# Attention stage: order of the vector engine's small work, place of four projections, and the shape of two turns on TensorE

### What is the reference?

```python
def _attn_level(x, w_qkv, b_qkv):
    qkv = (x @ w_qkv + b_qkv).reshape(B, T, 3, H, hd)
    q, k, v = ...                       # B = 8, T = 1024, H = 8, hd = 16
    scores = jnp.einsum('bhtd,bhsd->bhts', q, k) * D ** (-0.5)
    attn = jax.nn.softmax(scores, axis=-1)
    entropy = jnp.mean(-jnp.sum(attn * jnp.log(attn), axis=-1) / max_ent)
    out = jnp.einsum('bhts,bhsd->bhtd', attn, v)
    return out, entropy

def _fractal(x, w_qkv, b_qkv, depth):
    out, entropy = _attn_level(x, w_qkv, b_qkv)
    if depth < MAX_DEPTH:
        return out + (entropy < 0.8) * _fractal(out, w_qkv, b_qkv, depth + 1)
    return out
```

### Which lines change?

Four things are changed. `finish` and `half_done` are divided: `outputs` reads the turned outputs, scales them and frees `misc`; `row_sums` reduces the products and stores the sums, in step 2 of the next slot (second half) or in step 12 (first half). `split_max`, which splits the maxima into three bf16 parts, goes from step 1 to step 3, and `join_keys` from step 11 to 14. The projections `t4` to `t7` go from steps 2, 3, 5, 7 of the slots with p = 2 to steps 9 and 13 there and 4 and 6 of the slots with p = 3; GpSimd's copies `values(0)` and `values(1)` follow them to p = 3, between `room_of` and `squares`. The outputs are turned by eight products of 64 output rows and 66 columns in place of four transposes of 128 x 128, and the maxima by a product with an f32 result in place of a bf16 transpose.

```diff
--- before.py
+++ after.py
@@ -567,6 +567,7 @@
 AROWS = KROWS + SPLITS
 VW = 64
 V_AT, K_AT, ONE_AT, ONES = 0, HD, 2 * HD, 2 * HD
+OW = 2 * HD + 1
 GROUPS = 32
 NEAR = 2.0
 SEEN_WIDTH = 32
@@ -591,7 +592,7 @@
     return start if start < SLOTS else None
 
 
-TM_AT = {1: {9: 0, 13: 1, 14: 2, 15: 3}, 2: {2: 4, 3: 5, 5: 6, 7: 7}}
+TM_AT = {1: {9: 0, 13: 1, 14: 2, 15: 3}, 2: {9: 4, 13: 5}, 3: {4: 6, 6: 7}}
 
 
 def uses_at(s, i):
@@ -677,7 +678,6 @@
         scoreT = ctx.enter_context(nc.psum_tensor("s2_scoreT", [P, 2, HALF], F32))
         psV = ctx.enter_context(nc.psum_tensor("s2_psV", [P, HALF], F32))
         misc = ctx.enter_context(nc.psum_tensor("s2_misc", [P, HALF], F32))
-        misc_bf = misc[:, :].bitcast(BF16)
 
         consts_in = sem("consts_in")
         preset = sem("preset2")
@@ -930,16 +930,18 @@
                         wait_apart(pool, misc_free, done + 1 + BEGIN, preset)
                         values(2)
                         values(3)
-                    if with_max(s):
+                    if p == 3 and not last:
+                        room_of(s + 1, level)
+                        wait_apart(pool, misc_free, use(level, s, "t7") + 1 + BEGIN, preset)
+                        values(0)
+                        values(1)
+                        squares(s + 1, level)
+                    elif with_max(s):
                         squares(s + 1, level)
                         room_of(s + 1, level)
                     if p == 0 and not last:
                         pool.drain()
                         stage(level, b + 1)
-                    if p == 2 and not last:
-                        wait_apart(pool, misc_free, use(level, s, "t7") + 1 + BEGIN, preset)
-                        values(0)
-                        values(1)
                     if start is not None:
                         split(level * PROJECTIONS + (start // 2 + 1))
                     if s > 0:
@@ -1021,17 +1023,17 @@
 
                 def copy_max(count):
                     dve.wait_ge(misc_full, count)
-                    dve.tensor_copy(mT[:, :], misc_bf[0:SPLITS * 2 * TPB, 0:P]).then_inc(misc_free, 1)
+                    dve.tensor_copy(mT[:, :], misc[0:SPLITS * 2 * TPB, 0:P]).then_inc(misc_free, 1)
 
                 def add_bias(j, count):
                     dve.wait_ge(misc_full, count)
                     dve.tensor_tensor(qkv[:, j, :], misc[:, 0:3 * D], b_tm[:, :], ALU.add).then_inc(misc_free, 1)
 
-                def finish(p, th, b, count):
+                def outputs(p, th, b, count):
 
                     n = TPB // 2
                     dve.wait_ge(misc_full, count)
-                    o = misc[:, :].rearrange("p (t h c) -> p t h c", t=n, h=2)
+                    o = misc[:, 0:n * 2 * OW].rearrange("p (t h c) -> p t h c", t=n, h=2)
                     z = o[:, :, :, ONE_AT]
                     dve.reciprocal(rz[:, th, :, :], z)
                     dve.tensor_copy(zs[:, :, th * n:(th + 1) * n].rearrange("p h t -> p t h"), z)
@@ -1042,14 +1044,14 @@
                     dve.tensor_tensor(x.rearrange("p t (h c) -> p t h c", h=2), o[:, :, :, V_AT:V_AT + HD],
                                       rz[:, th, :, :].rearrange("p t (h o) -> p t h o", o=1).broadcast_to([P, n, 2, HD]),
                                       ALU.mult).then_inc(misc_free, 1)
-                    dve.tensor_reduce(dots[:, :, th * n:(th + 1) * n].rearrange("p h t -> p t h"), prod[:, :, :, :],
-                                      AX.X, ALU.add)
-                    dve.drain()
+
+                def row_sums(p, th, b):
+
+                    n = TPB // 2
                     d = dots[:, :, th * n:(th + 1) * n].rearrange("p h t -> p t h")
+                    dve.tensor_reduce(d, prod[:, :, :, :], AX.X, ALU.add)
+                    dve.drain()
                     dve.tensor_tensor(d, d, rz[:, th, :, :], ALU.mult)
-
-                def half_done(p, th, b, count):
-                    finish(p, th, b, count)
                     if th == 1:
                         dve.drain()
                         dve.tensor_copy(all_z[:, bass.ds(b * PAIRS + p, 1), :].rearrange("p o n -> p (o n)"),
@@ -1068,7 +1070,7 @@
                         for name in uses_at(s, i):
                             count = use(level, s, name) + 1
                             if name == "p1":
-                                half_done((s - 1) % PAIRS, 1, (s - 1) // PAIRS, count)
+                                outputs((s - 1) % PAIRS, 1, (s - 1) // PAIRS, count)
                             elif name == "m":
 
                                 dve.wait_ge(m_in[p], fill(level, s) * (16 * N_M))
@@ -1079,14 +1081,21 @@
                                     dve.wait_ge(v_ready, level * SLOTS + (b * PAIRS + 4))
                                 add_bias(int(name[1]), count)
                             elif name == "o0":
-                                half_done(p, 0, b, count)
+                                outputs(p, 0, b, count)
                             elif name == "o1":
-                                half_done(p, 1, b, count)
+                                outputs(p, 1, b, count)
+                                dve.drain()
+                                row_sums(p, 1, b)
+                                dve.drain()
                         if i == 1 and with_max(s):
-
                             join_groups(s + 1)
+                        if i == 2 and s > 0:
+                            row_sums((s - 1) % PAIRS, 1, (s - 1) // PAIRS)
+                        if i == 3 and with_max(s):
                             split_max((p + 1) % PAIRS, s + 1)
-                        if i == 11 and with_max(s):
+                        if i == 12:
+                            row_sums(p, 0, b)
+                        if i == 14 and with_max(s):
                             join_keys(s + 1, level)
 
                 def bound_lows(level):
@@ -1309,8 +1318,8 @@
                 def turn_max(count, ready):
                     pe.wait_ge(m_ready, ready)
                     wait_apart(pe, misc_free, count + BEGIN, preset)
-                    pe.transpose(misc_bf[0:SPLITS * 2 * TPB, 0:P], mparts[:, :, :].rearrange("p s n -> p (s n)"),
-                                 ident_bf[:, :]).then_inc(misc_full, 1)
+                    pe.matmul(misc[0:SPLITS * 2 * TPB, 0:P], mparts[:, :, :].rearrange("p s n -> p (s n)"), ident_bf[:, :],
+                              start=True, stop=True).then_inc(misc_full, 1)
 
                 def scores_again(level):
 
@@ -1351,11 +1360,15 @@
                                          start=(t == 0), stop=(t == TPB - 1))
                     last.then_inc(pv_done, 1)
 
+                used = ident[:, :].rearrange("p (h c) -> p h c", h=2)[:, :, 0:OW]
+
                 def turn_out(th, count, copied):
                     pe.wait_ge(out_copied, copied + BEGIN)
                     pe.wait_ge(misc_free, count + BEGIN)
                     for j in range(TPB // 2):
-                        last = pe.transpose(misc[:, bass.ts(j, P)], oT[:, th, bass.ts(j, P)], ident[:, :])
+                        for c in range(2):
+                            last = pe.matmul(misc[c * TILE:(c + 1) * TILE, j * 2 * OW:(j + 1) * 2 * OW],
+                                             oT[:, th, bass.ts(2 * j + c, TILE)], used, start=True, stop=True)
                     last.then_inc(misc_full, 1)
 
                 def first_scores(s, level, done=None):
```

More of the change, by code:

```diff
@@ L1044, in finish @@
                                       ALU.mult).then_inc(misc_free, 1)
-                    dve.tensor_reduce(dots[:, :, th * n:(th + 1) * n].rearrange("p h t -> p t h"), prod[:, :, :, :],
-                                      AX.X, ALU.add)
+                def row_sums(p, th, b):
+                    n = TPB // 2
+                    d = dots[:, :, th * n:(th + 1) * n].rearrange("p h t -> p t h")
+                    dve.tensor_reduce(d, prod[:, :, :, :], AX.X, ALU.add)
                     dve.drain()
-                    d = dots[:, :, th * n:(th + 1) * n].rearrange("p h t -> p t h")
                     dve.tensor_tensor(d, d, rz[:, th, :, :], ALU.mult)
-                def half_done(p, th, b, count):
-                    finish(p, th, b, count)
                     if th == 1:
```

### What did one profiled run look like?

How to read it: one execution, slowest core, us unless ns; L and a number is a source line. 1 busy time by engine, 2 the same in 40 slices (tenths; PEclk the granted TensorE clock), 3 DMA queues, 4 the chain that set the end, 5 groups by cost and what they waited for, 6 DMA issues and landing times. The chain is left out here.

```text
span 3495.1 us, 54825 instructions
## 1 busy us (share of the span) xinstructions
PE 2715.0 (78%) x15830; PEld 1191.2 (34%) x15837; DVE 2356.8 (67%) x4505; ACT 1630.7 (47%) x2841; POOL 1255.4 (36%) x1940
## 2 busy tenths in 40 slices
PE   3767655999989999999779999999999995553452
PEld 1333321333333333333213333333333332442231
DVE  5888855776767777777267776767777772787224
ACT  2544421555655555555515555556555554332110
POOL 4354413233323342332133232333333421355573
PEclk8888775999999999999869999999999997776675
DMA  1500001001011010110010010010100100000336
GB/s 59 169 7 11 6 0 59 26 33 41 16 49 36 29 47 25 41 38 20 3 55 32 25 47 31 35 38 19 50 34 29 47 11 7 18 13 9 93 98 166
DMA packets 138035, 137.21 MB, mean 39 GB/s; under 512 B 39611, under 2 KB 104153, under 8 KB 137728
## 3 DMA queue, kind: packets, MB, share of 16 engines
q1 hardware_dynamic: 127488, 122.28, 10.7%
q0 software_dynamic: 10240, 11.25, 1.1%
HBM read 79.44 MB, written 63.05 MB: 41 GB/s over the span
## 5 line engine op out<-in xcount | busy, mean ns | idle before, releaser
L1232 ACT ACTIVATE s_pt<-s_scoreT 128x512 f32<-128x512 f32 x2048 | 1111.1, 596 | 843.8 <-PE s_scoreT L1343 696.6
L993 DVE TENSOR_REDUCE s_mg<-s_score 128x32 f32<-128x1024 f32 x1024 | 1241.1, 1222 | 357.0 <-PE s_score L1305 334.8
L1350 PE MATMUL s_psV<-s_pt,s_v_aug 128*64 128x512 f32 x4096 | 1071.0, 600 | 1.3 <-ACT s_oT L1216 0.9
L1305 PE MATMUL s_score<-s_ka,s_qa 96*64 96x512 bf16 x4096 | 650.8, 396 | 103.2 <-DVE s_mg L993 71.1
L1343 PE MATMUL s_scoreT<-s_qa,s_ka 99*64 99x512 bf16 x4096 | 649.1, 387 | 47.1 <-ACT s_pt L1232 38.0
L896 POOL TENSOR_TENSOR s_mg<-s_mg,s_mx 128x512 f32<-128x512 f32 x64 | 67.0, 1047 | 1149.5 <-DVE s_mx L1000 1149.5
L1343 PEld LDWEIGHTS s_scoreT<-s_qa,s_ka 99*64 99x64 bf16 x4096 | 226.7, 110 | 622.5 <-ACT s_pt L1232 459.4
L1350 PEld LDWEIGHTS s_psV<-s_pt,s_v_aug 128*64 128x64 f32 x4096 | 292.9, 137 | 186.7 <-ACT s_oT L1216 18.0
L1305 PEld LDWEIGHTS s_score<-s_ka,s_qa 96*64 96x64 bf16 x4096 | 234.9, 112 | 345.8 <-DVE s_mg L993 135.7
L1601 POOL DMA_INDIRECT slot_x<-s_rows,s_slot_b x128 | 127.8, 999 | 118.8 <-DVE s_slot_b L1719 79.5
L1914 POOL DMA_INDIRECT pair_y<-s_ye,s_xe x128 | 125.1, 977 | 71.5 <-issue 37.6
(11 more groups left out here) (267 smaller groups left out, 3378.5 us busy)
## 6 DMA issues: line engine op xcount, KB each, us to landing
parts_dram<-s_parts SPq DMA_DIRECT2D x32, 768.0 KB, 3.3
s_ka<-parts_dram SPq DMA_DIRECT2D x128, 96.0 KB
s_qa<-parts_dram SPq DMA_DIRECT2D x128, 96.0 KB
slot_x<-s_empty SPq DMA_DIRECT2D x16, 516.0 KB, 7.0
s_xe<-slot_x SPq DMA_DIRECT2D x32, 258.0 KB, 2.7
pair_y<-s_empty SPq DMA_DIRECT2D x16, 512.0 KB, 7.0
s_ka<-parts_dram SPq DMA_DIRECT2D x128, 64.0 KB
s_qa<-parts_dram SPq DMA_DIRECT2D x128, 64.0 KB
```

What stands on the lines that cost most here:

```text
L993: dve.tensor_reduce(mg[s % 2][:, i, :], score[:, i % 2, :, :].rearrange("p b n -> p (b n)").rearrange("p (g n) -> p g n", g=GROUPS), AX.X, ...
L1232: act.activation(pt[:, h, i % 2, :], scoreT[:, h, :], ACT.Exp, scale=SCALE).then_inc(exp_done, 1)
L1305: last = pe.matmul(score[c * TILE:(c + 1) * TILE, i % 2, half, :], qa[r][0:KROWS, h, bass.ts(2 * t + c, TILE)], ka[r][0:KROWS, h, bass.ts( ...
L1350: last = pe.matmul(psV[h * VW:(h + 1) * VW, :], v_aug[p][:, t, h, :], pt[:, h, i % 2, :], start=(t == 0), stop=(t == TPB - 1))
```

### How long did it take before?

| | us |
|---|---|
| median of 3 runs | 3495.95 (3495.23 to 3507.14) |
| the profiled execution: its own time, its span | 3496.88, 3495.1 |
| busy: TensorE, VectorE, ScalarE, GpSimd | 2715.0 (78%), 2356.8 (67%), 1630.7 (47%), 1255.4 (36%) |
| granted TensorE clock, mean of the span | 0.886 of full |
| group maxima, `reduce_unit` (1024 of them) | 1241.1, 1222 ns each |
| exponentials (2048) | 1111.1, 596 ns each |
| one step of a slot in which nothing else is done, from its first transposed scores to the next step's (1528.63 to 1530.36) | 1.73 |

### What did the forecast say?

TensorE was taken to bound the attention, VectorE a few microseconds at each slot's start; 3496 - 83 (stalls) - 13 (turns) = 3400 us, put at 3408 us for waits at slot ends, 8 times in 10 between 3368 and 3455.

### Faster or slower?

Faster: a run takes 3.3% less time than it did.

The changed kernel takes 3385.78 us (median of 4 runs, 3382.38 to 3387.21). The kernel before, run beside it, took 3501.55 us (3495.23 to 3511.24). The ratio is 0.9666, with a 95% interval of 0.9637 to 0.9694: faster by 3.3%, or about 117 us (107 to 127 us by the interval).

What follows compares the result with a forecast made beforehand.

Steps and rivals of the forecast that it cites:

- That the start of each slot is VectorE's, and that the change relieves it: Slot starts: VectorE bounds for a few microseconds; stalls per batch row fall from 6.6 to 1.4 us, 83 us in all.
- The change takes no VectorE work away: VectorE at slot starts: row sums (1.0 us) and split (2.1 us) only move behind further reductions, their durations kept.
- That the wait for a bias goes: Slots with p = 2: with t4 and t5 out of steps 2 and 3, the bias wait goes, 2.3 us each time.
- That row sums and projections moved together bring something: Slot starts: row sums move behind further reductions, t4 and t5 leave steps 2 and 3; within the 83 us, not sized separately.
- The turns, 13 us: Turn of outputs on TensorE: eight products need 0.45 to 0.8 us against 0.59; 0.1 us gained on 128 turns, 13 us.
- GpSimd's copies, moved to the slots with p = 3, should still end in time: GpSimd at p = 3: the copies go ahead of the squares and should still end before step 14; no size given.
- Some freed time will turn into waits at slot ends: Slot ends: part of the freed time becomes waits, raising the forecast from 3400 to 3408 us.
- The way to end slower: 64-row turns cost 1.2 us each (+78 us), later split only shifts stalls (0 us saved): 3574 us; slower overall, chance 0.04.

### Why was the prediction right?

The main cause of the 117 us is that the change parted two instructions that met in nearly every slot: VectorE's split of the score maxima (four tiny operations that write them as three bf16 parts) and GpSimd's subtraction of the same maxima. Both began when the maxima were joined. GpSimd was first by 0.18 us, and the split's first operation, 0.17 us long by itself, took 0.86 us, in a stretch in which TensorE waits for VectorE. One line in the old kernel that lets GpSimd begin after the split, and nothing else, made it 69 us faster (3427.71 us, ratio 0.9797; 61 to 64 us at equal granted clock). In the changed kernel, the split put back to step 1 cost 50 us (3435.65 us), and the same line took 45 of them away again (3390.17 us). The next part is the cheaper turn of the outputs, 33 us.

- **That the start of each slot is VectorE's, and that the change relieves it: right.** The prediction counted 6.6 us of stalls in each batch row before and 1.4 us after, 16 times, so 106 and 22 us, and set the relief at 83 us. TensorE's own waits for VectorE fell from 101.9 to 26.6 us, by 75 us. Of the measured 117 us, 33 us hang on the turns (taken back alone), so that about 84 us are left for the rest. The waits of the weight loads, which it first called the price (142 us in 55 slots), overstate it: over the whole span of the old kernel the loads waited 190 us for VectorE, TensorE itself 101.9 us. And the 2.3 us each time that it read there are those for a bias (41.5 us, 18 times); those for reduced scores were 1.4 us (100.6 us, 71 times).
- **"The change takes no VectorE work away", so that the whole relief comes from the places of the work: this step missed.** The work is the same, but the split went from 2.1 us to 1.1 us, from its first operation to the next reduction. The prediction took its length as given and credited the relief to the places: row sums and split "behind further reductions". The runs showed that the place of the split is worth 4 us once it doesn't meet GpSimd, and meeting it costs 45 us. That the sum of 83 us came out is in this part luck: a split that stands further back and one that is 1 us shorter happened to relieve TensorE by similar amounts.
- **That the wait for a bias goes, because two projections no longer stand in steps 2 and 3, 2.3 us for each batch row: it went, but the cause is not single.** The loads' wait for a bias was 54.4 us before and 15.8 us in the change. With all four projections at their old places in the changed kernel it stayed at 16.2 us (3381.32 us), so moving them was not needed there. With the split, as long as before, put back to step 1 and the projections left at their new places it was 16.0 us. And the old kernel with the split only shortened still had 41.4 us. So the length of the split explains the smaller part. Later places for VectorE's work, or later projections with later row sums, are each enough; neither the projections nor the row sums were moved alone in the old kernel.
- **That row sums and projections moved together bring something: right, and not parted further.** The old order with only the GpSimd line and the new turns took 3411.28 us, 25 us more than the change. As the projections alone, taken back, cost nothing, the row sums in later steps are the likelier bearer of it; that was not run by itself, and a joint effect of both can't be excluded.
- **The turns, 13 us: right in kind, mis-sized.** A turn was to gain 0.1 us of 0.59; it gained 0.21 us, 0.11 within the turn and 0.10 ahead of it, and with transposes alone put back the kernel took 3418.91 us, 33 us more. The 0.1 us ahead of the turn could be read before: the turn began 0.96 us after the products with the values (1540.18 to 1541.14), the next 64-column product 0.86 us after them (1542.62 to 1543.48).
- **GpSimd's copies, moved to the slots with p = 3, should still end in time: right.** The reduction of the keys' sums of squares in step 14, which needs what GpSimd sums behind them, had no idle time before it in the change.
- **"Some freed time will turn into waits at slot ends", 8 us: of that size.** The wait for the loads of q and k, at the border of two slots, grew from 30.7 to 38.8 us. The prediction had let these waits stay and put the 8 us at slot ends in general.
- **The way to end slower, turns of 1.2 us and stalls only shifted: neither came.** The sixteen short weight loads hide: 0.47 us for the turn.

The predicted 3408 us lies 22 us above the measured 3385.78 us and the range of 3368 to 3455 us holds it. Most of the 22 us is the turns (33 in place of 13 us).

### What carries over to other kernels?

When a tiny instruction takes many times what its size asks for (0.89 us for 16 elements in a partition, with 0.17 us for its like), look at what the other engines did in that very stretch before its place in the order is discussed. Two engines that are released by the same event begin together. Where one then holds the other up, a wait that puts the long instruction behind the short one can be worth more than a new schedule: here one line in the old kernel made it 69 us faster, where all four changes together gave 117 us. And a sum that comes out right doesn't prove its terms: undo each part alone, and also the suspected meeting with the part left in place.

### What did the runs show of the hardware?

- A VectorE `tensor_scalar` of 128 x 16, f32 to bf16, took 0.17 us alone and 0.89 us beside a GpSimd `tensor_tensor` of 1.05 us that had begun 0.18 us ahead of it; it ended 0.03 us after GpSimd's, in each of the 62 slots (of 64) in which the two met. GpSimd's instruction wasn't slowed (1049 ns beside the split, 1047 ns without). VectorE's reduction out of PSUM beside the same instruction took its 1.22 us.
- The split's last operation, a `tensor_tensor` with two SBUF inputs, was held up as well, by GpSimd's instructions behind that one: it took 402 ns on average in the kernel before, and 176 ns with GpSimd's subtraction put behind the split.
- In the change the row sums now often meet GpSimd: their second operation went from 203 to 295 ns on average and the copy behind it from about 175 to 351 ns. A place that is free of one meeting can bring another. The split's first operation gave back 39 us of VectorE's busy time, and these two took 23 us.
- Eight products of 64 output rows and 66 f32 columns (16 instructions in the trace) took TensorE 0.47 us, four f32 transposes of 128 x 128 took 0.59 us, at the full granted clock. And the first transpose starts 0.1 us later behind 64-column products than a 64-column product does.
